# An expert layer whose packed rows carry a weight and an address in place of a row of gates

### What does this kernel compute?

```python
mod = (_silu(L0_c) @ L0_wmod).reshape(L0_c.shape[0], 6, 1, -1)
...
gb = (2 * (gb >= 0) - 1) * jnp.maximum(jnp.abs(gb), 0.25)
...
h = _layernorm(x, axis=-1) * (1 + cb) + sb
...
gates = (jnp.einsum('bsd,de->bse', x, gate_w) + gate_b) / temperature
weights, indices = jax.lax.top_k(gates, TOP_K)
weights = jax.nn.softmax(weights, axis=-1)
h = jnp.einsum('bsd,edf->bsef', x, W1) + b1
h = jax.nn.gelu(h, approximate=False)
all_out = jnp.einsum('bsef,efd->bsed', h, W2) + b2
expert_out = jnp.take_along_axis(all_out, indices[..., None], axis=2)
out = jnp.sum(expert_out * weights[..., None], axis=2)
...
x = x + gb * _L0_ffn_ref(h, ...)
```

### Which lines change?

A row has 130 numbers: the input, one weight and one address. ScalarE no longer makes gates. SyncE loads each unit's rows in whole, in one contiguous piece for each partition, and the separate load of the gates is gone. GpSimd copies weight and address of a unit out of the loaded rows into a ring of four units (`take`) before the buffer may be loaded anew, and sends results by the ring's addresses. VectorE scales by a weight that is broadcast along the row. The last pass multiplies by gb and works in place in its input tiles. VectorE's and GpSimd's loops over the units are unrolled.

```diff
-    ROW = 2 * D + 1
+    ROW = D + 2
+    WAYS = 4
...
             def load_x(u):
                 if u >= 2:
                     sp.wait_ge(xuT_mm, u - 1)
-                src = rows_dram[ds(row_of(u), BLK), 0:D].rearrange("(p t) d -> p t d", p=P)
-                sp.dma_start(xu[:, u % 2, :, :], src).then_inc(x_in[u % 2], 16)
-
-            def load_gates(u):
-                if u >= 2:
-                    sp.wait_ge(y_scaled, u - 1)
-                    sp.wait_ge(y_sent[u % 2], BT * 16 * (u // 2))
-                src = rows_dram[ds(row_of(u), BLK), D:ROW].rearrange("(p t) d -> p t d", p=P)
-                sp.dma_start(gu[:, u % 2, :, :], src).then_inc(g_in[u % 2], 16)
+                    sp.wait_ge(unit_taken, u - 1)
+                src = rows_dram[ds(row_of(u), BLK), :].rearrange("(p t) d -> p (t d)", p=P)
+                sp.dma_start(xu[:, u % 2, :, :].rearrange("p t d -> p (t d)"), src).then_inc(x_in[u % 2], 16)
...
             for step in range(-4, UNITS):
-                for load, u in ((load_x, step + 4), (load_w1, step + 3), (load_w2, step + 2), (load_gates, step + 1)):
+                for load, u in ((load_x, step + 4), (load_w1, step + 3), (load_w2, step + 2)):
...
-            def send(u, q):
-                wait_apart(pool, y_scaled, u + 1)
+            def take(u):
+
+                q = u % 2
+                pool.wait_ge(x_in[q], 16 * (u // 2 + 1))
+                if u >= WAYS:
+                    pool.wait_ge(y_sent[q], BT * 16 * (u // 2 - 1))
+                nc.gpsimd.tensor_copy(unit_w[:, u % WAYS, :], xu[:, q, :, D])
+                nc.gpsimd.tensor_copy(unit_to[:, u % WAYS, :], xu[:, q, :, D + 1].bitcast(U32)).then_inc(unit_taken, 1)
+
+            def send(u):
+
+                q = u % 2
+                pool.wait_ge(unit_taken, u + 1)
+                pool.wait_ge(y_scaled, u + 1)
                 for t in range(BT):
                     nc.gpsimd.indirect_dma_start(
-                        y_dram, bass.IndirectOffsetOnAxis(ap=gu[:, q, t, D:D + 1].bitcast(U32), axis=0),
+                        y_dram, bass.IndirectOffsetOnAxis(ap=unit_to[:, u % WAYS, t:t + 1], axis=0),
                         y_rows[:, q, t, :], None, bounds_check=2 * N - 1, oob_is_err=False).then_inc(y_sent[q], 16)
 
-            with pool.Fori(0, UNITS // 2) as h:
-                for q in range(2):
-                    send(2 * h + q, q)
-            send(UNITS - 1, 0)
+            take(0)
+            take(1)
+            for u in range(UNITS):
+                if u + 2 < UNITS:
+                    take(u + 2)
+                send(u)
...
-                act.wait_ge(wts_ready, g + 1)
-                for n in range(2):
-                    for t in range(GT):
-                        ins = nc.scalar.activation(row_buf[:, r, n, t, D:2 * D], gbB[:, b, :], ACT.Copy,
-                                                   scale=wts[:, k, n, t:t + 1])
-                ins.then_inc(gates_made, 1)
...
-            for g in range(NG):
-                q = g % 2
+            def add_up(g):
                 dve.wait_ge(y_loaded[g], 16)
-                nc.vector.tensor_tensor(out_sb[:, q, 0, :], y_in[:, g, 0, :], y_in[:, g, 1, :], ALU.add).then_inc(sum_chain, 1)
-                dve.wait_ge(sum_chain, g + 1)
-                if g >= 2:
-                    dve.wait_ge(out_stored[q], g // 2 * 16)
-                nc.vector.tensor_tensor(out_sb[:, q, 1, :], out_sb[:, q, 0, :],
-                                        x_sb[:, g, :, :].rearrange("p t d -> p (t d)"), ALU.add).then_inc(out_ready, 1)
+                nc.vector.tensor_tensor(y_in[:, g, 0, :], y_in[:, g, 0, :], y_in[:, g, 1, :], ALU.add).then_inc(summed, 1)
+
+            def gate_up(g):
+                dve.wait_ge(summed, g + 1)
+                nc.vector.tensor_tensor(
+                    y_in[:, g, 1, :].rearrange("p (t d) -> p t d", t=GT), y_in[:, g, 0, :].rearrange("p (t d) -> p t d", t=GT),
+                    gbB[:, g // KG:g // KG + 1, :].broadcast_to([P, GT, D]), ALU.mult).then_inc(gated, 1)
...
```

More of the change, by code:

```diff
@@ L144, in adaln_block @@
         gap = sb("gap", [P, KG, 3, GT])
-        wts = sb("wts", [P, KG, 2, GT])
         rank = sb("rank", [P, GT, E])
@@ L193, in adaln_block @@
                 w2u = su("w2u", [P, 2, W2ROW], F32R)
-                xu = su("xu", [P, 2, BT, D])
-                gu = su("gu", [P, 2, BT, D + 1])
+                xu = su("xu", [P, 2, BT, ROW])
+                unit_w = su("unit_w", [P, WAYS, BT])
+                unit_to = su("unit_to", [P, WAYS, BT], U32)
                 xuT = su("xuT", [P, 2, 2, BLK], F32R)
@@ L201, in adaln_block @@
             y_in = sf("y_in", [P, NG, 2, GT * D])
-            out_sb = sf("out_sb", [P, 2, 2, GT * D])
         psum = ctx.enter_context(nc.psum_tensor("psum", [P, 8 * 512], F32))
@@ L268, in adaln_block @@
             sem(n) for n in ("modB_mm", "modB_copied", "modB_ready", "rows_made", "x2T_ready", "h2_ready", "g_mm"))
-        h2_copied, logit_gap, gap_exp, wts_ready, gates_made, chosen_ready, tally_done, rank_mm, pos_ready = (
-            sem(n) for n in ("h2_copied", "logit_gap", "gap_exp", "wts_ready", "gates_made", "chosen_ready", "tally_done",
+        h2_copied, logit_gap, gap_exp, wts_ready, chosen_ready, tally_done, rank_mm, pos_ready = (
+            sem(n) for n in ("h2_copied", "logit_gap", "gap_exp", "wts_ready", "chosen_ready", "tally_done",
                              "rank_mm", "pos_ready"))
@@ L275, in adaln_block @@
         w12_loaded, w_split, w_stored = sem("w12_loaded"), sem("w_split"), sem("w_stored")
-        x_in, g_in, w1_in, w2_in, y_sent = ([sem(f"{n}{q}") for q in range(2)]
-                                            for n in ("x_in", "g_in", "w1_in", "w2_in", "y_sent"))
+        x_in, w1_in, w2_in, y_sent = ([sem(f"{n}{q}") for q in range(2)] for n in ("x_in", "w1_in", "w2_in", "y_sent"))
         xuT_mm, x_high, x_low, up_mm, gelu_done, low_done, down_mm, y_evac, back_mm, y_scaled = (
@@ L280, in adaln_block @@
                              "y_scaled"))
-        high_chain, sum_chain, out_ready = (sem(n) for n in ("high_chain", "sum_chain", "out_ready"))
-        out_stored = [sem(f"out_stored{q}") for q in range(2)]
+        unit_taken, high_chain, summed, gated, out_ready, out_stored = (
+            sem(n) for n in ("unit_taken", "high_chain", "summed", "gated", "out_ready", "out_stored"))
         y_loaded = [sem(f"y_loaded{g}") for g in range(NG)]
@@ L474, in _ @@
                 sp.wait_ge(out_ready, g + 1)
-                sp.dma_start(out_v[g].rearrange("p t d -> p (t d)"), out_sb[:, g % 2, 1, :]).then_inc(out_stored[g % 2], 16)
-            for q in range(2):
-                sp.wait_ge(out_stored[q], NG // 2 * 16)
+                sp.dma_start(out_v[g].rearrange("p t d -> p (t d)"), y_in[:, g, 0, :]).then_inc(out_stored, 16)
+            sp.wait_ge(out_stored, NG * 16)
         @block.gpsimd
@@ L568, in gate_rows @@
                     link(nc.gpsimd.memset(no_rows[:, :, :], 0.0))
-                    nc.gpsimd.memset(no_rows[:, :, 2 * D:ROW].bitcast(U32), NOWHERE).then_inc(no_rows_made, 1)
+                    nc.gpsimd.memset(no_rows[:, :, D + 1:ROW].bitcast(U32), NOWHERE).then_inc(no_rows_made, 1)
                     pool.wait_ge(modB_copied, 3)
@@ L666, in _ @@
                     pool.wait_ge(rows_sent[r], g // ROW_RING * 2 * GT * 16)
-                link(nc.gpsimd.tensor_copy(row_buf[:, r, :, :, 2 * D].bitcast(U32), dest[:, :, g * GT:(g + 1) * GT]))
+                link(nc.gpsimd.tensor_copy(row_buf[:, r, :, :, D + 1].bitcast(U32), dest[:, :, g * GT:(g + 1) * GT]))
                 pool.wait_ge(h2_copied, g + 1)
-                pool.wait_ge(gates_made, g + 1)
+                pool.wait_ge(wts_ready, g + 1)
                 pool.wait_ge(pos_ready, g + 1)
@@ L798, in evac_h2, with exp_gap @@
                 nc.scalar.activation(row_buf[:, r, 1, :, 0:D], row_buf[:, r, 0, :, 0:D], ACT.Copy).then_inc(h2_copied, 1)
-            def make_gates(g):
-                k, r, b = g % KG, g % ROW_RING, g // KG
+            def exp_gap(g):
+                k = g % KG
                 act.wait_ge(logit_gap, g + 1)
                 nc.scalar.activation(gap[:, k, 1, :], gap[:, k, 0, :], ACT.Exp).then_inc(gap_exp, 1)
-                act.wait_ge(wts_ready, g + 1)
-                for n in range(2):
-                    for t in range(GT):
-                        ins = nc.scalar.activation(row_buf[:, r, n, t, D:2 * D], gbB[:, b, :], ACT.Copy,
-                                                   scale=wts[:, k, n, t:t + 1])
-                ins.then_inc(gates_made, 1)
             act.wait_ge(modB_ready, 1)
@@ L815, in _ @@
             for g in range(NG):
-                make_gates(g)
+                exp_gap(g)
                 if g + KG < NG:
@@ L1115, in positions @@
             def positions(g):
-                k, r = g % KG, (g - KG) % ROW_RING
+                k, r, old = g % KG, g % ROW_RING, (g - KG) % ROW_RING
```

(55 more changed lines are left out.)

### Where does the old version spend its time?

The page is one execution under the profiler, slowest core; times in us unless marked ns, Lnnn a source line. Parts: engine busy times, 40 slices in busy tenths (PEclk is TensorE's granted clock), DMA queues, the critical chain, the costliest instruction groups (busy, mean ns, idle before and its releaser), DMA issues.

```text
span 1135.4 us, 25192 instructions
## 1 busy us (share of the span) xinstructions
PE 898.2 (79%) x7543; PEld 377.6 (33%) x7543; DVE 848.6 (75%) x1266; ACT 747.6 (66%) x1457; POOL 333.4 (29%) x673
## 2 busy tenths in 40 slices
PE   4769989999997997997997999997232297887850
PEld 3422222222332222232232232223232176666640
DVE  6889989998996997997996999883663165565533
ACT  2726878887886886886886888885233265565530
POOL 4441431031030130121121112113577235544550
PEclk9868999999998998998998999998555599999885
DMA  3341242232232222123223214101122466667636
GB/s 103 118 133 55 77 169 76 79 112 77 79 111 72 77 99 91 58 79 109 74 68 123 75 56 138 72 39 57 52 102 104 125 198 219 200 210 220 200 98 222
DMA packets 78374, 125.66 MB, mean 111 GB/s; under 512 B 12868, under 2 KB 47487, under 8 KB 78272
## 3 DMA queue, kind: packets, MB, share of 16 engines
q1 hardware_dynamic: 72256, 111.60, 30.2%
q0 software_dynamic: 6016, 12.64, 3.1%
HBM read 60.17 MB, written 65.46 MB: 111 GB/s over the span
## 4 chain that ended last, share of the span: by engine, by line
PE 47%; issue 12%; DMA 11%; ACT 10%; DVE 9%; POOL 6%; SPq 5%; DVEq 1%; ACTq 0%; POOLq 0%
PE psum L1309 18%; PE psum L1340 18%; ACT probs L779 8%; POOL rows_dram L673 5%; DMA w1u<-w_dram 4%; DVE nmax L987 3%; PE psum L1492 3%; PE psum L1297 2%; DMA q_stack<-nmaxT 2%; DMA y_dram<-y_rows,gu 2%; SPq L345 2%; PE psum L1326 2%; DMA out<-out_sb 1%; POOL y_dram L680 1%; ACT hid_hl L834 1%
## 5 line engine op out<-in xcount | busy, mean ns | idle before, releaser
L987 DVE TENSOR_REDUCE nmax<-psum 128x1 f32<-128x1024 f32 x512 | 594.4, 1217 | 69.9 <-PE psum L1297 67.2
L779 ACT ACTIVATE probs<-psum 128x512 f32<-128x512 f32 x1024 | 556.1, 595 | 115.1 <-PE psum L1309 108.9
L1309 PE MATMUL psum<-q_stack,k_stack 51*128 51x512 bf16 x1024 | 333.0, 390 | 41.6 <-issue 24.4
L1297 PE MATMUL psum<-k_stack,q_stack 48*128 48x512 bf16 x1024 | 333.7, 396 | 13.8 <-DVE nmax L987 11.2
L1340 PE MATMUL psum<-probs,v_stage 128*32 128x256 f32 x4096 | 332.5, 397 | 0.7
L544 POOL CAST nmax_p<-nmax 128x8 bf16<-128x8 f32 x64 | 12.1, 189 | 482.3 <-DVE nmax L987 482.3
L1340 PEld LDWEIGHTS psum<-probs,v_stage 128*32 128x32 f32 x4096 | 81.6, 108 | 205.4 <-ACT probs L779 145.4
L1309 PEld LDWEIGHTS psum<-q_stack,k_stack 51*128 51x128 bf16 x1024 | 68.3, 93 | 243.7 <-ACT probs L779 172.7
L680 POOL DMA_INDIRECT y_dram<-y_rows,gu x92 | 95.7, 1040 | 123.0 <-DVE y_rows L1182 101.1
L1168 DVE TENSOR_TENSOR hid_hl<-hid,hid_hl 128x512 fp32r<-128x512 f32 x92 | 64.3, 699 | 79.8 <-ACT hid_hl L834 78.2
L1492 PE MATMUL psum<-xuT,w1u 128*128 128x512 f32 x276 | 81.3, 451 | 32.8 <-DMA w1u<-w_dram 28.5
(11 more groups left out here) (174 smaller groups left out, 743.1 us busy)
## 6 DMA issues: line engine op xcount, KB each, us to landing
rows_dram<-no_rows SPq DMA_DIRECT2D x65, 514.0 KB, 3.9
w1u<-w_dram SPq DMA_DIRECT2D x23, 514.0 KB, 4.5
w2u<-w_dram SPq DMA_DIRECT2D x23, 512.5 KB, 4.7
gu<-rows_dram SPq DMA_DIRECT2D x23, 258.0 KB
xu<-rows_dram SPq DMA_DIRECT2D x23, 256.0 KB, 3.5
w_dram<-w_parts SPq DMA_DIRECT2D x8, 514.0 KB, 4.5
w_dram<-w_parts SPq DMA_DIRECT2D x8, 512.5 KB, 6.1
w_raw<-in_L_ffn_W SPq DMA_DIRECT2D x16, 256.0 KB, 4.1
```

The lines of the kernel that those rows point to most:

```text
L779: nc.scalar.activation(probs[:, kt % RING, half * 512:(half + 1) * 512], st_bank(s, j), ACT.Exp, scale=SCALE).then_inc(exp_done, 1)
L987: nc.vector.tensor_reduce(nmax[:, s, qt:qt + 1], bank(mx_bank((s - AHEAD) % SLOTS, qt), 2), AX.X, ALU.max, negate=True).then_inc(mx_free, 1)
L1297: ins = mm(bank(at + half), q_stack[rows_of(s, 0, ROWS), place(s), qt * P:(qt + 1) * P], k_stack[rows_of(s, 0, ROWS), place(s), half * 512 ...
L1309: mm(st_bank(s, j), k_stack[rows_of(s, 0, KROWS), place(s), kt * P:(kt + 1) * P], q_stack[rows_of(s, 0, KROWS), place(s), half * 512:(half ...
```

### What were the times without the change?

| Stretch of the span, us | TensorE busy, us | VectorE | ScalarE | GpSimd | granted clock | GB/s |
|---|---|---|---|---|---|---|
| 795 to 892, router and row scatter | 21.99 | 48.50 | 27.11 | 65.80 | 0.52 | 87 |
| 892 to 922, first units | 20.61 | 12.45 | 15.42 | 0.00 | 0.72 | 185 |
| 922 to 1048, units | 105.36 | 72.27 | 72.47 | 63.12 | 0.96 | 206 |
| 1048 to 1090, units | 35.03 | 23.07 | 23.02 | 20.02 | 0.92 | 205 |
| 1090 to 1110, last results | 4.96 | 2.54 | 1.37 | 12.58 | 0.66 | 27 |
| 1110 to 1135, last pass | 0.00 | 10.52 | 0.00 | 0.00 | 0.50 | 252 |

### What happened to the run time?

Slower: a run takes 2.3% more time than it did.

The changed kernel takes 1167.15 us (median of four runs, 1163.82 to 1168.25) where the kernel before took 1140.47 us beside it: a ratio of 1.0233, 95% interval 1.0205 to 1.026. It is slower by 27 us. The profiled execution's span grows from 1135.4 to 1165.5 us, by 30.1.

The account below looks back on a forecast made before the run. No engine is full; a ring of waits sets the units' pace. A new ring costs 30 us, less savings of some 5, 2, some 2 and perhaps 1: about 20 us slower, 1161 us, range 1146 to 1174.

Parts of the forecast that it names:

- a new ring of waits carries two units in a turn instead of three: In the units: scale_rows(u) now holds w1(u+4), through it scale_rows(u+2); two units a turn where the old ring carried three.
- The size of the turn: New ring in the units: one turn takes 20 to 21 us, about 10 us a unit, against 25.5 us for three before.
- to the next scale_rows: Last link of the new ring: from TensorE's start on up to the next scale_rows, 6.9 us.
- Over all units the loss: In the units: 1.5 us more a unit over some 20 units, or 30 us.
- The gains: Savings in gates, last pass, last unit and attention, set against the 30 us loss; net about 20 us slower.
- The gates: ScalarE's gates of each group, 2.44 us on the chain, go at the start and at the ring's reuse: some 5 us.
- Attention: The halved clearing during attention gives perhaps 1 us.
- The last pass: The wait for the stores goes, but 10.51 us lie behind the loads and VectorE gains eight multiplies: 2 us gained.
- The last unit's gates: At the end of the units: the last unit no longer waits for gates, some 2 us gained.
- The strongest way to the other side: In the units: w1 lands in about 3 us, sends undelayed, ring some 17 us, 8.5 a unit: 1131 us; faster 0.12.

### Why was the prediction right?

The main cause of the 27 us is an order, not a cost: GpSimd copies weight and address of unit u+3 only behind the sends of unit u (its four scatters of result rows), and through the load of the rows this holds back w1, the first weight matrix, of unit u+4. In the middle of the units, one unit took 11.05 us where it had taken 8.76. With the copy ahead of the sends (and room for the copies of six units in place of four, which alone changes nothing: 1168.16 us) the changed kernel takes 1100.15 us; with just such a wait added to the kernel before (and GpSimd's loop unrolled for it), that one takes 1179.92 us against 1135.97 beside it.

Two names are needed below: up is the unit's multiplication by w1 on TensorE, and scale_rows VectorE's multiplication of its result rows by their weight.

The step "a new ring of waits carries two units in a turn instead of three" was right. (A ring of waits is a chain whose last step releases its first again; a turn is once around.) The trace after shows turns of 21 to 23 us, and each link where the program's indices put it: sends, copies, rows, w1, up, the next scale_rows.

The size of the turn was put at 20 to 21 us, 10 us a unit, though the links as listed add up to 20.6 to 21.6; it was 22.1 us on average, 11.05 a unit. Link by link, in the turn that starts at 1045.85 us of the trace after: scale_rows to the end of the sends 6.7 us (6.9 expected), to the rows' load 1.2 (1.5), to w1 1.1 (1.3), to TensorE 4.8 (4 to 5), to the next scale_rows 9.0 (6.9). Only the last was off. The 6.9 us were read where TensorE had waited 1.72 us for w1 and took 3.02 us for the twelve matmuls of up; after, it had been idle for 7.32 us, and the same twelve took 5.32. The windows (stretch, us, busy us of each engine, granted clock, DMA share, GB/s) show the clock. Before, full speed in that up:

```profile
1041.00:1044.00 3.00, 2.96 (x13) 2.41 (x14) 0.59 (x1) 1.89 (x4) 2.11 (x3) 1.00 0.23 87
```

After, half speed, the level of 1.2 GHz, through most of the wait and most of up:

```profile
1054.00:1059.60 5.60, 0.00 (x0) 0.00 (x0) 0.00 (x0) 0.00 (x0) 4.26 (x6) 0.54 0.76 226
1059.60:1062.00 2.40, 2.37 (x6) 1.89 (x7) 0.00 (x0) 0.69 (x2) 0.00 (x0) 0.50 0.60 174
1062.00:1065.00 3.00, 3.00 (x10) 2.32 (x9) 1.79 (x3) 2.54 (x5) 0.00 (x0) 0.56 0.82 234
```

So a longer wait pays twice: 2.3 us of the turn are a slow up after it. The Trainium skill, in the page "TensorE: Matmul & The Clock Gate", Part 1, describes a gate that halves the clock of a TensorE that has been idle; the 0.50 here agrees. The trace before had such a row as well: the very next up there, behind a wait of 3.26 us, took 4.61, and read from that row the link would have come out longer.

```profile
1050.96 4.61 PE L1492 MATMUL psum<-xuT,w1u 128*128 128x512 f32 x12 [3.26 <-DMA w1u<-w_dram]
```

In the whole kernel the matmuls of up took 91.4 us after, 81.3 before and 73.5 with the copy ahead of the sends.

Over all units the loss was 41.8 us where 30 were expected (1.5 us a unit over some 20 units). The new ring held for nine turns, from the first scale_rows to the nineteenth; these 18 units took 200.6 us where they had taken 151.1, a loss of 2.75 us a unit. Toward the end no more rows are left to load ahead of w1, the ring opens, and the last four units took 20.7 us instead of 28.4, which gave 7.7 back.

The gains were put at 10 us, and outside the units they came to 11.7, but elsewhere than said, so that this sum came out close is in part luck:

- The gates, "5 us in all" for ScalarE's 2.44 us on the chain: wrong. GpSimd's 64 row scatters took 81.8 us from the first start to the last before and 81.9 after, one behind the other. The ScalarE work on the chain (852.91 to 856.47) was no stall; the scatter that it released had 0.30 us of idle time before it, the same as those around it. Only the start moved, by 0.8 us against the end of attention.
- Attention, "perhaps 1" for the halved clearing: 7.5. ScalarE's last evacuation there starts at 774.67 instead of 782.21. TensorE's waits in attention lost one row, shown here from the kernel before; after has no such wait of the matmuls:

```profile
PE psum L1309 <- DMA q_stack<-nmaxT: 6.1, 5, 1.8
```

These are small transfers on SyncE's queue behind the clearing, whose pieces went from 514 to 260 KB and from 3.9 to 2.1 us to landing. That the smaller clearing took the wait away is argued from these rows; no run had the clearing alone.

- The last pass, "2 us": it gained 3.9 (from the landing of the last send to the end 25.9 before, 22.0 after).
- The last unit's gates, "some 2 us": the last scale_rows came 3.9 us closer to that of unit 20 (7.6 instead of 11.5 us), which is part of the 7.7 above, but GpSimd needs four sends a unit, and three units of them now queued up. From the last scale_rows to the last send it takes 8.1 us instead of 5.4, so 2.7 of the 3.9 were given back.
- The first units: the first up came 10.7 us earlier, 8.2 of which the last scatter's start explains; part of the rest is the first w1, on the chain for 3.30 us instead of 4.66.

The strongest way to the other side, a ring of 17 us through quicker landing and quicker sends, did not come: w1 landed in 4.4 us against 4.5, and the sends took 6.7 us from scale_rows to their end.

In sum: 41.8 lost, 10.5 gained ahead of the units and 1.2 behind them give the 30.1 us between the two profiled spans. By the medians the loss was 27 us where 20 were forecast (1167.15 against 1161). The term that was too small is the turn, above all its last link, which was sized with a TensorE at full clock; that the ring let go of the last units set off a part of it.

### What carries over to other kernels?

Where no engine is full, look for the ring: follow each wait, with the unit that it is for, until you are back at the start, and divide the turn by the units that it has moved on; a removed wait helps only if no other one closes a shorter ring. Here a copy of 0.2 us, placed one step too late in GpSimd's order, made the change 27 us slower than the kernel before; placed one step earlier, with room for two more units, it made it 37 us (3.4%) faster. Loads that one engine issues in program order hand a wait on to everything behind them, so what need not wait goes in front; then one sees which load pays instead: with w1 issued ahead of the rows the changed kernel took 1129.38 us, and TensorE waited for the second weight matrix (17.2 us over 14 units).

### What was not expected of the hardware?

In the kernel before, a wait of the rows' load for GpSimd's four indirect DMAs (the sends of a unit) was added in two ways. A bare semaphore increment in GpSimd's program, written behind the four, fired while they were still being issued: it stands at 1058.90 us, SyncE went on to the load at 1059.01, and the last of the four ended at 1062.42. A small copy that carries the increment ran, in the other kernel, behind the fourth (ended 1060.61, copy at 1060.60). The kernel took 1150.79 us (a single run) with the first signal and 1179.92 with the second, for which GpSimd's loop was unrolled as well. The Trainium skill's page "Perfetto Trace Analysis", section "Sequencer Loop", says that an engine's sequencer pushes engine instructions into a queue and starts control instructions itself; these rows fit that reading, if the scatters are such engine instructions; no row here shows the queue itself.

An indirect scatter cost GpSimd about 1.27 us from start to start whether its 128 rows had 257 numbers (81.8 us for 64) or 130 (81.9): halving the row changed the transfer (median issue to landing 2.8 us before, 2.3 after), not the issue.
